# Gated graph layer on an 8192 x 8192 adjacency: exchange transfers issued by another engine, inverse roots by Newton steps

## The edit

The loads of q, the stores of x1 and of y, and the loads of the first two hop-only chunks are issued by ScalarE instead of SyncE, at the same steps or near them. ScalarE's square roots and VectorE's reciprocal of them are replaced by an inverse root on VectorE: a first value from the bits, then three Newton steps, each instruction waiting for the one before. The steps of the exchange and of the final norm that follow the roots move up by one or two; the loads of y for fused hops move back by three.

```diff
-MID = dict(evac0=-3, deg=0, evac1=1, deg_rd=1, cols=0, upd=3, relu=4, beta=4, rows=5, stat1=6, root1=7, inv1=8,
-           norm1=8, affine=9, stat2=11, root2=12, inv2=13, norm2=13, y=14, yhi=15, ylo=16, x1=14, keep=17, yt=20, yadd=21)
-FIN = dict(res=-4, z=1, scale=2, bias=3, stat=4, root=5, inv=6, norm=6, out=7)
+MID = dict(evac0=-3, deg=0, evac1=1, deg_rd=1, cols=0, upd=3, relu=4, beta=4, rows=5, stat1=6, inv1=6,
+           norm1=7, affine=8, stat2=10, inv2=10, norm2=11, y=12, yhi=13, ylo=14, x1=12, keep=15, yt=20, yadd=21)
+FIN = dict(res=-4, z=1, scale=2, bias=3, stat=4, inv=4, norm=5, out=6)
...
-                if step < GATES and at == RANGE - 1 and rg < NC - 1:
-                    load_q(rg + 1, 0)
-                if step < GATES and at == 2 and rg > 0:
-                    load_q(rg, 1)
                 for f, (r, c) in enumerate(fused_loads):
-                    if step == r * RANGE + V * (2 * (NC - r + c) - 2) + 2:
+                    if step == r * RANGE + V * (2 * (NC - r + c) - 2) + 5:
                         load_y(f)
...
-                if (c := at_mid("x1", step)) is not None:
-                    keep_x1(c)
-                if (c := at_mid("keep", step)) is not None and c < NC - 1:
-                    first = [i for i, r in enumerate(plan.chunk_range) if r == c + 1][:2]
-                    sp.wait_ge(x1_kept, DMA * (c + 1))
-                    sp.wait_ge(yhi_rd, c + 1)
-                    for i in first:
-                        load_chunk(sp, True, i)
-                    keep_y(c)
...
+            def load_q(rg, h):
+                act.wait_ge(q_kept, DMA * 2 * (NC - 1))
+                act.wait_ge(logits_done, rg * RANGE - (0 if h else V))
+                act.dma_start(q_sb[:, :, bank(h)].bitcast(F32), q_dram[:, :, rg * CW + h * RB:rg * CW + (h + 1) * RB]
+                             ).then_inc(q_in[h], DMA)
+
+            def keep_x1(c):
+                act.wait_ge(x1_rd, c + 1)
+                act.dma_start(x1_dram[c], mid_tiles(c)[4]).then_inc(x1_kept, DMA)
+
+            def keep_y(c):
+                act.wait_ge(ylo_rd, c + 1)
+                act.dma_start(yf_dram[c], y_f[2][:, :]).then_inc(y_kept, DMA)
+                act.dma_start(ys_dram[c], y_s[2][:, :, :].rearrange("p a b -> p (a b)").bitcast(F32)).then_inc(y_kept, DMA)
+
+            def first_chunks(c):
+                act.wait_ge(x1_kept, DMA * (c + 1))
+                act.wait_ge(yhi_rd, c + 1)
+                for i in [i for i, r in enumerate(plan.chunk_range) if r == c + 1][:2]:
+                    load_chunk(act, True, i)
...
-                nc.scalar.activation(root[:, :], degs[:, :], ACT.Sqrt)
-                nc.scalar.activation(sd[:, :], mv[:, :, 1], ACT.Sqrt, bias=eps_col[:, :]).then_inc(sd1, 1)
...
+            def rsqrt(dst, src, plus):
+                link(nc.vector.tensor_scalar(root[:, :], src, plus, None, ALU.add))
+                link(nc.vector.tensor_scalar(guess[:, :], root[:, :].bitcast(I32), 1, None, ALU.logical_shift_right))
+                link(nc.vector.tensor_scalar(dst.bitcast(I32), guess[:, :], -1.0, float(0x5F3759DF), ALU.mult, ALU.add))
+                for n in range(3):
+                    link(nc.vector.tensor_tensor(sd[:, :], dst, dst, ALU.mult))
+                    link(nc.vector.scalar_tensor_tensor(out=sd[:, :], in0=sd[:, :], scalar=-0.5, in1=root[:, :],
+                                                        op0=ALU.mult, op1=ALU.mult))
+                    link(nc.vector.scalar_tensor_tensor(out=dst, in0=sd[:, :], scalar=1.5, in1=dst,
+                                                        op0=ALU.add, op1=ALU.mult))
...
             def inverse():
-                links[0] += 1
-                nc.vector.reciprocal(rstd[:, :], sd[:, :]).then_inc(chain, 1)
-                dve.wait_ge(chain, links[0])
+                rsqrt(rstd[:, :], mv[:, :, 1], EPS)
...
             def invert1(c):
-                dve.wait_ge(sd1, c + 1)
+                dve.wait_ge(var1, c + 1)
+                dve.wait_ge(deg_rd, c + 1)
                 dve.wait_ge(x1_rd, c)
-                nc.vector.reciprocal(dinv[:, c * KT:(c + 1) * KT], root[:, :])
+                rsqrt(dinv[:, c * KT:(c + 1) * KT], degs[:, :], 1.0)
                 inverse().then_inc(inv1, 1)
```

More of the change, by code:

```diff
@@ L7 @@
 F32R = mybir.dt.float32r
+I32 = mybir.dt.int32
 ALU = mybir.AluOpType
@@ L186, in build @@
         degs, root, sd, rstd, nmr = (sb(n, [P, KT]) for n in ("degs", "root", "sd", "rstd", "nmr"))
+        guess = sb("guess", [P, KT], I32)
         stats = sb("stats", [P, KT, 6])
@@ L223, in build @@
             "xt_ps", "xt_rd", "mt_ps", "mt_rd", "m_ps", "m_rd", "k_ps", "khi_rd", "klo_rd", "qhi_rd", "qlo_rd")
-        acc0_out, acc1_out, deg_ps, deg_rd, upd_ps, relu_rd, rows_ps, var1, sd1, inv1, n_rd, beta_rd, gam_rd, n2_rd = sems(
-            "acc0_out", "acc1_out", "deg_ps", "deg_rd", "upd_ps", "relu_rd", "rows_ps", "var1", "sd1", "inv1", "n_rd",
+        acc0_out, acc1_out, deg_ps, deg_rd, upd_ps, relu_rd, rows_ps, var1, inv1, n_rd, beta_rd, gam_rd, n2_rd = sems(
+            "acc0_out", "acc1_out", "deg_ps", "deg_rd", "upd_ps", "relu_rd", "rows_ps", "var1", "inv1", "n_rd",
             "beta_rd", "gam_rd", "n2_rd")
[L227 to L230, removed]
+        var2, inv2, x1_rd, y_rd, yhi_rd, ylo_rd, yt_ps, yt_added, chain = sems(
+            "var2", "inv2", "x1_rd", "y_rd", "yhi_rd", "ylo_rd", "yt_ps", "yt_added", "chain")
+        z_ps, z_rd, zb_rd, zr_rd, var3, inv3, o_rd = sems(
+            "z_ps", "z_rd", "zb_rd", "zr_rd", "var3", "inv3", "o_rd")
         block = ctx.enter_context(nc.Block())
@@ L326, in keep_chunk @@
                     sp.dma_start(q_dram[:, 1, col_at(c)], p_qlo.bitcast(F32)).then_inc(q_kept, DMA)
[L328 to L332, removed]
             def load_y(f):
@@ L356, in load_cols @@
                     sp.dma_start(by_slot(t[2][a * BLK:(a + 1) * BLK, :]), src).then_inc(xres_in, DMA)
[L358 to L365, removed]
             def load_res(c):
@@ L586, in relu @@
                 nc.scalar.activation(mid_tiles(c)[1], mid_ps(c)[:, :], ACT.Relu, bias=bu_col[:, :]).then_inc(relu_rd, 1)
-            def deviation1(c):
-                act.wait_ge(var1, c + 1)
-                act.wait_ge(deg_rd, c + 1)
-                nc.scalar.activation(root[:, :], degs[:, :], ACT.Sqrt)
-                nc.scalar.activation(sd[:, :], mv[:, :, 1], ACT.Sqrt, bias=eps_col[:, :]).then_inc(sd1, 1)
             def normalise(dst, src):
@@ L602, in norm1 @@
                 normalise(mid_tiles(c)[3], mid_ps(c)).then_inc(n_rd, 1)
-            def deviation2(c):
-                act.wait_ge(var2, c + 1)
-                nc.scalar.activation(sd[:, :], mv[:, :, 1], ACT.Sqrt, bias=eps_col[:, :]).then_inc(sd2, 1)
             def norm2(c):
@@ L634, in scale_z @@
                 last.then_inc(z_rd, 1)
-            def deviation3(c):
-                act.wait_ge(var3, c + 1)
-                nc.scalar.activation(sd[:, :], mv[:, :, 1], ACT.Sqrt, bias=eps_col[:, :]).then_inc(sd3, 1)
             def norm3(c):
@@ L660, in _ @@
                     sigmoid(step)
+                if step + 1 < GATES and (step + 1) % RANGE == 0:
+                    load_q((step + 1) // RANGE, 1)
+                if step + 1 < GATES - V and (step + 1 + V) % RANGE == 0:
+                    load_q((step + 1 + V) // RANGE, 0)
                 if (step + 1) % (2 * V) == 0 and NC <= (j := (step + 1) // (2 * V) + 1) < NC * NC:
@@ L685, in _ @@
                     relu(c)
-                if (c := at_mid("root1", step)) is not None:
-                    deviation1(c)
                 if (c := at_mid("norm1", step)) is not None:
                     norm1(c)
-                if (c := at_mid("root2", step)) is not None:
-                    deviation2(c)
                 if (c := at_mid("norm2", step)) is not None:
@@ L697, in _ @@
                     y_high(c)
+                if (c := at_mid("x1", step)) is not None:
+                    keep_x1(c)
+                if (c := at_mid("keep", step)) is not None and c < NC - 1:
+                    first_chunks(c)
+                    keep_y(c)
                 if (c := at_fin("scale", step)) is not None:
                     scale_z(c)
-                if (c := at_fin("root", step)) is not None:
-                    deviation3(c)
                 if (c := at_fin("norm", step)) is not None:
@@ L934, in degrees @@
                 dve.wait_ge(deg_ps, c + 1)
-                nc.vector.tensor_scalar(degs[:, :], mid_ps(c)[:, 0:KT], 1.0, None, ALU.add).then_inc(deg_rd, 1)
+                nc.vector.tensor_copy(degs[:, :], mid_ps(c)[:, 0:KT]).then_inc(deg_rd, 1)
             def moments(src):
@@ L945, in _, with link @@
             links = [0]
+            def link(op):
+                links[0] += 1
+                op.then_inc(chain, 1)
+                dve.wait_ge(chain, links[0])
+            def rsqrt(dst, src, plus):
[8 more added lines that the diff above has]
```

(9 more changed lines are left out.)

## The computation

```python
# x: (8192, 128), adj: (8192, 8192), both float32; layernorm over the last axis, eps 1e-5
messages = x @ W_msg + b_msg
q, k = messages @ W_q, messages @ W_k
gates = sigmoid(q @ k.T / sqrt(128) + gate_bias) * adj * adj      # both priors are adj
updated = relu(concat([x, gates @ messages], 1) @ W_upd + b_upd)
x1 = layernorm(x + (layernorm(updated) * ln_gamma + ln_beta))
a_hat = adj + eye
dinv = rsqrt(sum(a_hat, -1))
out = layernorm(x1 + relu(((a_hat * dinv[:, None] * dinv[None, :]) @ x1) @ W + b))
```

## The kernel as it stood

| what | value |
|---|---|
| median of 3 runs | 3031.37 us (3030.61 to 3033.62) |
| profiled execution, its own time | 3020.74 us |
| its span | 3018.6 us |
| TensorE matmul busy | 2628.9 us, 87% |
| VectorE, ScalarE, GpSimd busy | 1726.8, 1516.7, 1993.5 us |
| bytes moved | 588.27 MB, mean 195 GB/s |
| TensorE waits for the gate product (L763 on L903) | 195.6 us in 56 waits, longest 21.2 us |
| VectorE waits for the gate stream's chunks (L896) | 287.5 us |
| SyncE waits for the second norm before it stores x1 (L360) | 255.1 us in 7 waits, longest 44.0 us |
| chain of waits, by engine | PE 62%, DMA 13%, issue 6%, ACT 5%, SPq 5%, POOL 5%, DVE 4% |

### Its profile

One profiled execution on the slowest core, in us unless ns is written; L12 is line 12 of the kernel. 1 busy time (PEld: TensorE's weight loads), 2 busy tenths in 40 slices (PEclk: granted clock), 3 DMA queues, 4 the chain that ended last, 5 costly groups with the idle time before them and its releaser, 6 DMA issues.

```text
span 3018.6 us, 25977 instructions
## 1 busy us (share of the span) xinstructions
PE 2628.9 (87%) x8326; PEld 1580.3 (52%) x8326; DVE 1726.8 (57%) x1929; ACT 1516.7 (50%) x1729; POOL 1993.5 (66%) x1321
## 2 busy tenths in 40 slices
PE   7888969987998799969997799987999869998664
PEld 4555535544564456536664466644666546664443
DVE  5565647655655665546655466654665536655454
ACT  4555645564556455645456444463554635543233
POOL 4666548674777577748777477665777757776443
PEclk9999979998999899979999899998999979999887
DMA  9888898979987997699687887777877687849994
GB/s 223 209 213 226 186 206 188 216 168 209 208 195 163 239 228 160 161 209 283 157 184 169 218 215 208 172 177 186 216 211 190 151 180 223 217 114 215 200 197 105
DMA packets 494685, 588.27 MB, mean 195 GB/s; under 512 B 18387, under 2 KB 453334, under 8 KB 494550
## 3 DMA queue, kind: packets, MB, share of 16 engines
q1 hardware_dynamic: 276950, 305.57, 43.6%
q10 hardware_dynamic: 217600, 281.05, 37.3%
HBM read 548.54 MB, written 38.01 MB: 194 GB/s over the span
## 4 chain that ended last, share of the span: by engine, by line
PE 62%; DMA 13%; issue 6%; ACT 5%; SPq 5%; POOL 5%; DVE 4%; ACTq 0%; DVEq 0%; POOLq 0%
PE acc L763 22%; PE lg L748 17%; PE hop_ps L788 12%; PE hop_ps L795 9%; DMA nat_g<-in_adj 7%; DMA nat_h<-in_adj 4%; SPq L266 3%; DMA nat_h<-in_x 2%; POOL degp L461 2%; POOL degp L459 2%; DVE adjT L896 1%; ACT lg L568 1%; DVE sq L903 1%; ACT nat_h L596 1%; ACT sq L564 1%
## 5 line engine op out<-in xcount | busy, mean ns | idle before, releaser
L763 PE MATMUL acc<-sq,m_sb 128*128 128x512 f32 x2048 | 1019.7, 622 | 195.7 <-DVE sq L903 195.6
L568 ACT ACTIVATE lg<-lg,gb_col 128x1024 f32<-128x1024 f32 x512 | 556.5, 1087 | 942.3 <-PE lg L748 934.4
L748 PE MATMUL lg<-q_sb,k_sb 128*128 128x512 f32 x3072 | 1024.6, 469 | 2.4 <-issue 2.4
L465 POOL TENSOR_TENSOR adj_lo<-adjT,adj_hi 128x1024 fp32r<-128x1024 f32 x256 | 609.8, 2384 | 613.8 <-ACT adj_hi L575 613.3
L903 DVE TENSOR_TENSOR sq<-lg,sq 128x1024 f32<-128x1024 f32 x512 | 620.8, 1212 | 659.0 <-ACT lg L568 658.7
L896 DVE STREAM_TRANSPOSE adjT<-nat_g 128x1024 f32<-128x1024 f32 x512 | 624.0, 1226 | 435.3 <-DMA nat_g<-in_adj 287.5
L748 PEld LDWEIGHTS lg<-q_sb,k_sb 128*128 128x128 f32 x3072 | 594.3, 193 | 356.9 <-issue 239.0
L459 POOL TENSOR_TENSOR degp<-degp,adjT 128x512 f32<-128x512 f32 x496 | 636.4, 1283 | 94.9 <-DVE adjT L896 59.4
L763 PEld LDWEIGHTS acc<-sq,m_sb 128*128 128x128 f32 x2048 | 396.6, 198 | 553.8 <-issue 350.4
L461 POOL TENSOR_TENSOR degp<-degp,adjT 128x512 f32<-128x512 f32 x496 | 634.7, 1280 | 38.9
L564 ACT ACTIVATE sq<-adjT 128x1024 f32<-128x1024 f32 x512 | 538.0, 1051 | 67.5 <-DVE adjT L896 64.2
(11 more groups left out here) (95 smaller groups left out, 683.9 us busy)
## 6 DMA issues: line engine op xcount, KB each, us to landing
nat_g<-in_adj SPq DMA_DIRECT2D x260, 512.0 KB, 10.1
nat_g<-in_adj ACTq DMA_DIRECT2D x252, 512.0 KB, 7.0
nat_h<-in_adj SPq DMA_DIRECT2D x172, 512.0 KB, 8.3
nat_h<-in_adj ACTq DMA_DIRECT2D x116, 512.0 KB, 7.6
k_sb<-k_split ACTq DMA_DIRECT2D x56, 1024.0 KB, 8.6
m_sb<-messages ACTq DMA_DIRECT2D x56, 512.0 KB, 8.2
y_s<-y_split SPq DMA_DIRECT2D x21, 512.0 KB, 11.4
k_split<-k_sb SPq DMA_DIRECT2D x8, 1024.0 KB, 5.4
```

The source lines that it names most:

```text
L465: nc.gpsimd.tensor_tensor(adj_lo[t.split % SPLIT][:, :], adjT[t.n % RING][:, :], adj_hi[t.split % SPLIT][:, :].bitcast(F32), ALU.subtract) ...
L568: nc.scalar.activation(lg[g % 2][:, :], lg[g % 2][:, :], ACT.Sigmoid, bias=gb_col[:, :], scale=float(D) ** -0.5).then_inc(probs, 1)
L748: last = nc.tensor.matmul(lg[g % 2][:, bank(slot)], k_sb[j % 2][:, kp, tile_at(2 * t.v + slot)], q_sb[:, qp, bank(h)], start=(kp == 0 and ...
L763: last = nc.tensor.matmul(acc[:, bank(h)], m_sb[j % 2][:, tile_at(2 * t.v + slot)], sq[g % SQR][:, bank(slot)], start=(at in (0, V) and sl ...
```

## Timing with the edit

About level: a run takes 0.38% more time than it did.

| | median us | range | ratio to the kernel before, 95% interval |
|---|---|---|---|
| before | 3025.3 | 3019.55 to 3034.15 | |
| changed | 3037.33 | 3028.0 to 3043.49 | 1.0038 (1.0028 to 1.0048) |

The changed kernel is slower by 12 us, or 0.38%. The profiled executions have spans of 3018.6 us (before) and 3034.8 us (changed). The first fence is the head of the page of the changed kernel.

A forecast was written before the change was run, and what follows sets the result against it. The prediction took TensorE to bound most of the kernel, but not the exchange, where gate loads queue behind SyncE's waiting store. It summed 3031 - 40 + 14 - 30 + 2 to about 2975 us, range 2915 to 3040 us.

The forecast's parts named there:

- Gate loads freed against a blocked ScalarE: Exchange: TensorE's wait of 26 us less 17 us of sigmoids held back, 9 us gained in each of seven, 40 counted.
- the 22 us that the prediction reads there: Exchange, kernel before: SyncE takes 22 us to issue the burst of eight hop loads and two stores.
- Table loads for Newton steps: Exchange: 4 to 5 us of ScalarE table loads leave, 36 VectorE operations of about 7 us come; 14 us lost in all.
- the wash that the prediction names: Exchange: table loads against VectorE's short linked operations come out even, or lose 2 us each.
- The tail: Kernel's end: inverse and norm a step earlier take 4 us off a 26 us period; eight chunks give 30 us.
- The 2 us on the last inverse: End of the tail: the last inverse costs 2 us.
- The strongest way to slower: Exchange: full queue blocks ScalarE longer than SyncE was, 10 us more each, 3075 us; slower by any way 0.17.
- The halves of gate chunks queued behind the burst: Exchange, within the strongest way to slower: ScalarE's own halves of the gate chunks wait behind the burst.

## Afterwards

### Why the prediction was wrong

A range of rows has 64 gate steps; the exchange between two ranges lies in the first 24 of the next one. Times of steps are means over the seven exchanges, from gate product to gate product on VectorE.

**The main cause.** The change frees SyncE and so ends the wait for late gate loads, which is worth 17.5 us in each of seven exchanges (steps 16 to 24 of a range: 51.2 to 33.7 us). It pays that back in two places. ScalarE issues the burst (the first two hop-only chunks of the new range, in eight parts of 512 KB, and the two stores of y) in one piece and for about 23 us computes no sigmoid; with the same transfers issued one a step the kernel took 2958.26 us, 79 us less than changed. And VectorE executes chains of 25 and 13 dependent small operations, 13 us an exchange, in place of 6 us of table loads and roots on ScalarE; with one Newton step in place of three it took 2970.17 us, 67 us less. The move of the transfers alone was a gain all the same: without the Newton roots and their earlier steps the kernel took 3004.66 us, 20 us less than before. The Newton roots and their earlier steps on top of it cost 33 us and made the whole slower by 12 us. These sizes are those of single edits and are not to be added.

**Which steps of the prediction failed.** Two in the exchange: it priced every chained VectorE operation at 0.2 us, with no term for GpSimd at work beside the chain, and it netted the burst against the freed loads at 9 us gained an exchange where 4 us came. One in the tail: it counted the chain there once, 2 us on the last inverse, and not in each period.

**Gate loads freed against a blocked ScalarE: 9 us gained an exchange, 40 us counted. Wrong in size.** The mechanism on both sides was named, and the times of the burst were read from SyncE's issues. But the gain was put at 26 us and was 17.5, and the loss at 17. The step that holds the burst took 23.4 us (step 15 to 16), against 3.9 with the burst spread. Only 13.4 us of the loss show between the two kernels in steps 14 to 16, since the kernel before already waits for a late gate load there (6.9 us in range 5). That leaves 4 us net an exchange, some 29 us in seven (an estimate from these steps), near the 20 us that the transfers alone gave. The burst on ScalarE took 24.6 us from sigmoid to sigmoid rather than 17, with single issues up to 5.64 us. On SyncE, before, the eight loads and two stores took 18.2 us; the 22 us that the prediction reads there include two loads of y and a gate load behind them. Why the same transfers took longer on ScalarE was not tested; SyncE, now free, had issued four transfers of its own between 1660.2 and 1662.4 us, just as the burst began, and the windows show the DMA engines full (1.10) at 245 GB/s. The Trainium skill says in "DMA: Bandwidth & Descriptors", under "Issuing engines are not separate DMA queues", that the time a sequencer takes to issue a transfer is usually small beside the transfer; by that the move to ScalarE would have been nearly free. The trace agrees while the engines have room (0.3 to 0.5 us an issue) and differs when they are full (1.85 to 5.64 us, and the transfer issued in 5.64 us landed 17.9 us after that issue began).

**Table loads for Newton steps: 2 us lost an exchange, 14 in all. Wrong by a factor of nearly three.** Steps 6 to 14 went from 40.8 to 46.3 us, 5.5 lost an exchange. An operation and its semaphore take 0.2 us, as assumed, in the first inversion (degrees and first norm, 4.8 us for 25, from start to start), where GpSimd stands idle. In the second (second norm), each other operation stood until a GpSimd degree sum was done, and 13 operations took 8.1 us. With GpSimd's sums cut there they took 2.4 us, steps 6 to 14 fell to 39.9 us, and the kernel 3000.43 us, 37 us less. So without that hold the swap would have been the wash that the prediction names (39.9 against 40.8 us before), and the hold is about as large as the 33 us that the Newton roots and their earlier steps cost. The kernel before already showed it: the last factor of the norm (nmr, two inputs) took 0.83 to 1.25 us in each second inversion, beside a GpSimd operation, and 0.17 us in six of the seven first ones. The Trainium skill states it in "SBUF — State Buffer", "SBUF: two separate sides": VectorE and GpSimd share a port pair under an exclusive lock held for a whole instruction, by VectorE only with two SBUF inputs or in a two-port mode. The trace agrees with the lock.

**The tail: 30 us gained, 2 us lost. Wrong.** The tail, from the last gate product to the end, gained 2.1 us in all. The final norm did move up a step, but a period of the tail fell only from 26.9 to 25.4 us (mean of five, from one chunk's z product, the last matmul of a chunk of the second layer, to the next in the two traces), not by 4. The 2 us on the last inverse were right: from the last z to the end 20.2 became 22.3 us. But the chain stands in every period. With one Newton step the period was 24.4 us and the tail 14.5 us shorter; by that proportion three Newton steps cost the tail some 22 us (an estimate: one and a half times 14.5). So the earlier norm may well have given most of what was forecast, and the chains took it back; a run with the earlier norm and the old roots, which would show it, was not made.

**The strongest way to slower** (ScalarE in front of a full queue for longer than SyncE stood, 3075 us) did not come true. ScalarE did stand, but with the transfers alone moved the kernel was 20 us faster than before, since the freed SyncE gave back more than the block took. That the whole became slower, at 3037 us, came from the chains, which this story has not. The halves of gate chunks queued behind the burst, its second part, did not stop the gates: VectorE's longest wait for one was 8.4 us.

**Why parts and whole don't add.** The transfers alone gave 20 us, the Newton roots alone nothing measurable, both together lost 12. While gate loads return late, they set when the gates go on, and VectorE's chains fit in before; once SyncE is free the chains are exposed. The run with the roots alone supports this by its steps. In steps 0 to 14 it lost 5.7 us an exchange (65.9 to 71.6), and in steps 14 to 24 it got 5.6 us back (64.3 to 58.7). In the changed kernel, the one with one Newton step and the one with GpSimd's sums cut, steps 14 to 24 take 60.3 to 60.6 us: what the chains cost or save there stays. What is left open is why ranges 1 and 2 lost 7.6 us outside the exchange, and range 6 as much inside it.

### What to carry to other kernels

An engine that computes on the critical path should issue large transfers one at a time between its instructions: what an issue costs is read at a moment when the DMA engines are as busy as they will be, not from an issue while they have room. Moving small work off one engine is priced by the chain it makes on the next, dependent operation by dependent operation, by what runs beside it, and in every stage where it stands. An operation that takes several times its usual time in one place of the kernel before (nmr here) tells what its neighbours there will take. Before counting a saved wait, ask which other wait was hiding behind it, and time both halves of the change apart.

### What the runs showed of the hardware

- A VectorE operation on 8 elements a partition took 0.17 us alone. When it started while a GpSimd tensor operation ran (not in its last 0.1 us), it ended 0.02 to 0.03 us after that one, and so took 1.03 to 1.24 us when it started just behind a sum of 1.27 us, and up to 2.29 us behind a subtraction of 2.4 us. It held for TENSOR_SCALAR with one input (float32 and int32) as for two inputs. Reducing the GpSimd operations to 32 elements took it away entirely in that window.
- RECIPROCAL on the same 8 elements was not held: beside a running GpSimd operation it took 0.15 to 0.16 us (ten times in the kernel before). Nor was the copy of 8 elements from PSUM (0.12 to 0.13 us, eight times in the changed kernel).
- Issuing a 512 KB transfer took ScalarE 0.3 to 0.5 us with room in the DMA engines (share 0.33 in the window before the burst) and 1.85 to 5.64 us with them full (1.10); no activation started between those issues.
